# The front of a two-layer kernel: routing steps spread over the attention, outputs added by VectorE, a bf16 table, and no barrier before the experts

### What is the reference?

```python
xn = _layernorm(x)
# attention of layer 0: B, T, C = 4, 512, 512
att = softmax(where(mask, scores, -inf)); y = einsum('bhns,bhsd->bhnd', att, v)
a = y @ Wo + bo
# experts of layer 0: E, TOPK, H, I = 8, 2, 512, 1024
logits = SOFTCAP * tanh((xn @ w_gate) / SOFTCAP)
_, idx = top_k(softmax(logits), TOPK)          # weights = probs * mask
for e in range(E):
    h = silu(xn @ w1[e]) * (xn @ w3[e])
    out = out + h @ w2[e] * weights[:, e:e + 1]
x = x + a + out
```

### What does the change do?

Routing: the steps on VectorE (`pick`, `choose`, ranks, slots, tiles) are dealt to steps 3 to 9 instead of 2, 3, 5 and 7; the chain of seven additions for `upto` becomes one product with a triangular mask and one reduction. The one-hot matrices of the table are bf16, the token number is split into two halves that bf16 holds, and the table is a job at place C of step 14.

Outputs: `bo` is broadcast over the rows by a DMA and added to the residual by GpSimd ahead of time, so the fourth product of an output goes. VectorE adds all 16 outputs; before, it added eight, and ScalarE copied and GpSimd added the other eight. Outputs stand at other places.

Handover: there is no barrier between front and experts. The first rows are transposed after step 17, two weight splits and the split of the rows stand in steps 16 to 18, chunks 2 and 3 of the weights are asked for ahead of the last batch's output stores, and the first two up-projections stand behind the last output. The PSUM banks are ordered so that only `y_ps` shares its banks with the outputs. Two masks of the scores become one product.

```diff
+        SLOT = {..., (5, "C"): [("rank", 0, 0)], (14, "C"): [("table", 0, 0)]}
...
-            SLOT[(e, "A")] = [("back", b, 0)]
-            SLOT[(e, "C")] = [("out", b, 0)]
-            SLOT[(e + 1, "A")] = [("out", b, 1)]
-            SLOT[(e + 1, "C")] = [("out", b, 2)]
-            SLOT[(e + 2, "A")] = [("out", b, 3)]
+            SLOT[(e, "B" if b < BATCH - 1 else "A")] = [("back", b, 0)]
+            out_at = [(e + 1, "A"), (e + 2, "A"), (e + 3, "A"), (e + 4, "A")]
+            if b == BATCH - 2:
+                out_at = [(e + 1, "A"), (e + 1, "C"), (e + 2, "A"), (e + 2, "C")]
+            elif b == BATCH - 1:
+                out_at = [(e + 1, "A"), (e + 1, "B"), (e + 1, "C"), (e + 2, "A")]
+            for t, at in enumerate(out_at):
+                SLOT[at] = [("out", b, t)]
...   pool
-            def add_residual(n):
-                freed(eng, ("out", n // RT, n % RT))
+            def bias_residual(n):
                 eng.wait_ge(res_in[n % RT], 16 * (n // RT + 1))
-                eng.tensor_tensor(res[:, n % RT, :], outs[:], res[:, n % RT, :], ALU.add).then_inc(added, 1)
+                eng.tensor_tensor(res[:, n % RT, :], bo_rows[:], res[:, n % RT, :], ALU.add).then_inc(biased, 1)
...   sp
+            eng.dma_start(bo_rows[:], bo.rearrange(row_, o=1).to_broadcast([P, D])).then_inc(wo_in, 16)
             for n in range(NT):
-                if n % 2:
-                    eng.wait_ge(added, n // 2 + 1)
-                else:
-                    freed(eng, ("out", n // RT, n % RT))
+                if n == RT * LATE:
+                    early["next_chunks"](eng)
+                freed(eng, ("out", n // RT, n % RT))
                 eng.dma_start(dst_t[n], res[:, n % RT, :]).then_inc(stored[n % RT], 16)
...   act
-                    elif what == "out" and t % 2:
-                        ...
-                        free(nc.scalar.copy(outs[:], bank(job)), job)
-                if s in (NH, NH + 1):
-                    eng.wait_ge(s_done, RT * NH)
-                    early["split_hi"](eng, s - NH)
+                if s == NH:
+                    eng.wait_ge(s_done, 3 * NH)
+                    early["split_hi"](eng, 0)
+                elif s == NH + 2:
+                    early["first_hi"](eng)
+                    early["split_hi"](eng, 1)
...   dve
-                link(eng.tensor_copy(upto[:, 0:1], ntile[:, 0:1]))
-                for e in range(1, EXPERTS):
-                    link(eng.tensor_tensor(upto[:, e:e + 1], upto[:, e - 1:e], ntile[:, e:e + 1], ALU.add))
+                link(eng.tensor_tensor(steps[:], ntile[:].unsqueeze(1).to_broadcast(e2), up_to[:], ALU.mult))
+                link(eng.tensor_reduce(upto[:], steps[:], AX, ALU.add))
...
                     elif what == "out":
-                        n = RT * g + t
-                        if t % 2:
-                            continue
                         made(eng, job)
-                        eng.wait_ge(res_in[t], 16 * (g + 1))
+                        eng.wait_ge(biased, RT * g + t + 1)
                         free(eng.tensor_tensor(res[:, t, :], bank(job), res[:, t, :], ALU.add), job)
...
+                jobs(s, "A")
+                if s == NH + 2:
+                    early["first_lo"](eng)
                 jobs(s, "B")
-                if s == NH + 1:
-                    early["split_lo"](eng, 0)
+                if s == NH + 2:
+                    early["split_lo"](eng, 1)
...
             jobs(LAST - 1, "C")
-            early["split_lo"](eng, 1)
...   pe
-            def table(half):
-                ...
-                    last = eng.matmul(s_ps[:, 0, 0:SC], at_place[:, k, t, :], at_chunk[:, k, t, :],
-                                      start=(n == 0), stop=(n == TOPK * NT - 1))
+                    elif what == "table":
+                        eng.wait_ge(weighed, 2 * TOPK)
+                        for n in range(TOPK * NT):
+                            k, t_ = divmod(n, NT)
+                            eng.wait_ge(spread, n + 1)
+                            last = eng.matmul(o[:, 0:2 * SC], at_place[:, k, t_, :],
+                                              at_token[:, k, t_].rearrange("p h c -> p (h c)"),
+                                              start=(n == 0), stop=(n == TOPK * NT - 1))
...
-                        eng.matmul(o, otl[:, c], wo_hi[:], start=False, stop=False)
-                        last = eng.matmul(o, ones_r[:], bo_pair[:], start=False, stop=True)
+                        last = eng.matmul(o, otl[:, c], wo_hi[:], start=False, stop=True)
...
                 jobs(s, "C")
-                if s in (NH + 1, NH + 2):
-                    table(s - NH - 1)
+                if s == NH + 1:
+                    eng.wait_ge(exp_done, RT * NH)
+                    early["first_turned"](eng)
+            eng.wait_ge(tl_done, 2 * NH)
+            early["first_up"](eng, 0)
+            early["first_up"](eng, 1)
...   experts
+        x_ps = ps(st, "x_ps", [P, KC, SLOTS])
         up_ps = [[ps(st, f"up{w}_{q}", [P, CSUB * SLOTS]) for w in (1, 3)] for q in range(2)]
         y_ps = ps(st, "y_ps", [P, 2, D])
-        x_ps = ps(st, "x_ps", [P, KC, SLOTS])
...
+        def next_chunks(eng):
+            e = eng.value_load(tile_expert[0:1, 0:1], min_val=0, max_val=EXPERTS - 1)
+            for c in (2, 3):
+                eng.wait_ge(wlo_done, c - 1)
+                load(eng, e, c)
...   program
         for k, stage in enumerate(stages):
-            if k < LAST_BARRIER + 1:
-                begin(eng, k)
+            if k == 2:
+                begin(eng, 1)
             stage[name](eng)
-            if k < LAST_BARRIER:
+            if k == 1:
                 end(eng)
```

More of the change, by code:

```diff
@@ L273, in front_stage @@
         res = sb(st, "res_l0", [P, RT, D])
-        at_place = sb(st, "at_place", [P, TOPK, NT, P])
+        at_place = sb(st, "at_place", [P, TOPK, NT, P], BF16)
         at_chunk = sb(st, "at_chunk", [P, TOPK, NT, SC])
-        outs = sb(st, "out_rows_l0", [P, D])
+        at_token = sb(st, "at_token", [P, TOPK, NT, 2, SC], BF16)
+        found = sb(st, "found", [P, SC])
+        wo_hi = sb(st, "wo_hi", [P, D], F32R)
+        wo_lo = sb(st, "wo_lo", [P, D], F32R)
+        bo_rows = sb(st, "bo_rows", [P, D])
         s_ps = ps(st, "s_ps_l0", [P, 2, SEQ])
@@ L300, in front_stage @@
         r_step, chosen_done, tiles_done = (sem(n) for n in ("r_step", "chosen_done", "tiles_done"))
-        wh_step, placed, spread, added, weighed, table_done, token_done = (
-            sem(n) for n in ("w0_hi_step", "placed", "spread", "added", "weighed", "table_done", "token_done"))
+        wh_step, placed, spread, biased, weighed, token_done = (
+            sem(n) for n in ("w0_hi_step", "placed", "spread", "biased", "weighed", "token_done"))
         turned_done, turned_free = sem("turned_done0"), sem("turned_free0")
@@ L308, in front_stage @@
             LEAD += [("qkv", b, 2), ("qkv", b, 3)]
-        SLOT = {(2, "A"): [("q", 3, 0)], (2, "B"): [("k", 3, 0)], (5, "C"): [("rank", 0, 0)]}
+        SLOT = {(2, "A"): [("q", 3, 0)], (2, "B"): [("k", 3, 0)], (5, "C"): [("rank", 0, 0)], (14, "C"): [("table", 0, 0)]}
         for p in range(NH // 2):
@@ L361, in front_stage @@
         W_STEPS = 11
+        IOTAS = 9
         x_b = x.rearrange("b (t p) d -> b p t d", p=P)
@@ L440, in pool @@
             rope(0, 1)
-            eng.iota(token[:], pattern=[[P, NT]], base=0, channel_multiplier=1,
+            eng.iota(token[:, 0], pattern=[[P, NT]], base=0, channel_multiplier=0,
                      allow_small_or_imprecise_dtypes=True).then_inc(iota_done, 1)
+            eng.iota(token[:, 1], pattern=[[0, NT]], base=0, channel_multiplier=1,
+                     allow_small_or_imprecise_dtypes=True).then_inc(iota_done, 1)
+            eng.memset(up_to[:], 1.0).then_inc(iota_done, 1)
+            eng.wait_ge(iota_done, 3)
+            eng.affine_select(out=up_to[:], in_=up_to[:], compare_op=ALU.is_ge, fill=0.0, base=0,
+                              pattern=[[1, EXPERTS], [-1, EXPERTS]], channel_multiplier=0).then_inc(iota_done, 1)
             eng.iota(e_iota[:], pattern=[[0, NT], [1, EXPERTS]], base=0, channel_multiplier=0,
@@ L469, in place @@
                     eng.tensor_scalar(at_place[:, k, t, :], lane[:], place_f[:, k, t:t + 1], None, ALU.is_equal).then_inc(spread, 1)
-            def add_residual(n):
-                freed(eng, ("out", n // RT, n % RT))
+            def bias_residual(n):
                 eng.wait_ge(res_in[n % RT], 16 * (n // RT + 1))
-                eng.tensor_tensor(res[:, n % RT, :], outs[:], res[:, n % RT, :], ALU.add).then_inc(added, 1)
-            eng.wait_ge(iota_done, 6)
+                eng.tensor_tensor(res[:, n % RT, :], bo_rows[:], res[:, n % RT, :], ALU.add).then_inc(biased, 1)
+            eng.wait_ge(wo_in, 32)
+            for n in range(RT):
+                bias_residual(n)
+            eng.wait_ge(iota_done, IOTAS)
             eng.wait_ge(placed, 1)
```

(165 more changed lines are left out.)

64 lines of the change are left out of this document (20 added, 44 removed).

### Where does the old version spend its time?

The page is one execution under the profiler, slowest core; times in us unless marked ns, Lnnn a source line. Parts: engine busy times, 40 slices in busy tenths (PEclk is TensorE's granted clock), DMA queues, the critical chain, the costliest instruction groups (busy, mean ns, idle before and its releaser), DMA issues.

```text
span 1588.3 us, 25434 instructions
## 1 busy us (share of the span) xinstructions
PE 1462.1 (92%) x9236; PEld 1271.8 (80%) x9236; DVE 981.7 (62%) x1427; ACT 781.6 (49%) x1380; POOL 317.1 (20%) x341
## 2 busy tenths in 40 slices
PE   4879989889999999999999959989999999999997
PEld 4857779779999999999999947767777787877875
DVE  7577545546666566656656635554376667676684
ACT  2356535434444443444444334455376556565673
POOL 7614321065444453001000022220000000000000
PEclk9989979999999999999999979999999999999999
DMA  6744368857676657666666434543344345444531
GB/s 219 219 126 139 105 234 275 282 186 236 218 237 227 231 198 237 224 207 217 209 213 200 157 119 159 185 185 133 107 132 150 103 138 168 116 132 139 141 100 40
DMA packets 169019, 279.67 MB, mean 176 GB/s; under 512 B 10737, under 2 KB 94193, under 8 KB 166898
## 3 DMA queue, kind: packets, MB, share of 16 engines
q1 hardware_dynamic: 153954, 235.19, 46.3%
q0 software_dynamic: 9552, 33.04, 6.0%
q10 hardware_dynamic: 5440, 10.49, 1.7%
HBM read 218.38 MB, written 60.29 MB: 175 GB/s over the span
## 4 chain that ended last, share of the span: by engine, by line
PE 70%; DVE 11%; ACT 7%; DMA 6%; issue 4%; POOL 1%; SPq 0%; ACTq 0%; POOLq 0%; DVEq 0%
PE up L1442 25%; PE y_ps L1459 12%; PE pj_l L2167 11%; PE o_ps_l L2206 3%; PE t_ps_l L2197 3%; DMA x<-r_d 3%; PE mlp_ps L1777 2%; PE s_ps_l L2187 2%; DVE w_lo L1371 2%; ACT p_l L1989 2%; PE hid_ps L1759 2%; DMA w_raw<-in_L_ffn_w 2%; PE pj_l L989 2%; ACT w_hi L1315 1%; DVE nmax_l L2070 1%
## 5 line engine op out<-in xcount | busy, mean ns | idle before, releaser
L1442 PE MATMUL up<-xs_hi,w_hi 128*128 128x256 f32 x1280 | 360.6, 282 | 10.9 <-DVE w_lo L1371 8.1
L1442 PE MATMUL up<-xs_lo,w_hi 128*128 128x256 f32 x1280 | 359.3, 281 | 0.0
L1442 PE MATMUL up<-xs_hi,w_lo 128*128 128x256 f32 x1280 | 359.1, 281 | 0.0
L1371 DVE TENSOR_TENSOR w_lo<-w_raw,w_hi 128x3072 fp32r<-128x3072 f32 x80 | 272.1, 3401 | 119.9 <-ACT w_hi L1315 119.0
L1442 PEld LDWEIGHTS up<-xs_hi,w_hi 128*128 128x128 f32 x1280 | 242.9, 190 | 18.1 <-DVE w_lo L1371 11.3
L1442 PEld LDWEIGHTS up<-xs_lo,w_hi 128*128 128x128 f32 x1280 | 242.8, 190 | 2.7
L1442 PEld LDWEIGHTS up<-xs_hi,w_lo 128*128 128x128 f32 x1280 | 242.7, 190 | 0.0
L1315 ACT CAST w_hi<-w_raw 128x3072 fp32r<-128x3072 f32 x80 | 221.6, 2770 | 27.3 <-DMA w_raw<-in_L_ffn_w 13.6
L1989 ACT ACTIVATE p_l<-s_ps_l,nmax_l 128x512 f32<-128x512 f32 (+3 forms) x256 | 133.4, 527 | 93.0 <-DVE nmax_l L2070 90.6
L2070 DVE TENSOR_REDUCE nmax_l<-s_ps_l 128x1 f32<-128x512 f32 (+3 forms) x256 | 113.4, 485 | 91.3 <-PE s_ps_l L2190 90.4
L1336 ACT ACTIVATE silu<-up 128x512 f32<-128x512 f32 x80 | 48.0, 600 | 221.6 <-PE up L1442 221.6
(11 more groups left out here) (302 smaller groups left out, 2988.6 us busy)
## 6 DMA issues: line engine op xcount, KB each, us to landing
w_raw<-in_L_ffn_w SPq DMA_DIRECT2D x240, 512.0 KB, 4.6
q_stack<-q_moved SPq DMA_DIRECT2D x60, 256.0 KB, 4.4
k_stack<-k_moved SPq DMA_DIRECT2D x60, 256.0 KB, 4.5
q_moved<-q_hi_lo SPq DMA_DIRECT2D x20, 512.0 KB, 2.6
k_moved<-k_hi_lo SPq DMA_DIRECT2D x20, 512.0 KB, 4.2
y_d<-y_rows ACTq DMA_DIRECT2D x20, 512.0 KB, 3.3
xin<-in_L_attn_x SPq DMA_DIRECT2D x4, 1024.0 KB, 6.8
xn_d<-xin SPq DMA_DIRECT2D x4, 1024.0 KB, 4.8
```

The source lines that it names most:

```text
L1371: eng.tensor_tensor(wlo[s][:], raw[:, r, :], whi[s][:].bitcast(F32), ALU.subtract).then_inc(wlo_done, 1)
L1442: last = eng.matmul(up_ps[q][n][:, j * SLOTS:(j + 1) * SLOTS], w[s][:, at], v[:, k, :], start=(step == 0), stop=(step == 3 * KC - 1))
```

### How fast was the old version?

| | |
|---|---|
| median of 3 runs | 1586.46 us (1584.18 to 1586.64) |
| profiled execution | 1590.38 us, span 1588.3 us |
| PE / DVE / ACT / POOL busy | 1462.1 / 981.7 / 781.6 / 317.1 us |
| 120 to 160 us: PE, DVE, ACT busy, granted clock | 37.80, 28.61, 26.57 us, 0.91 |
| 160 to 200 us | 38.35, 22.25, 21.88 us, 0.91 |
| 200 to 240 us | 34.02, 19.53, 15.87 us, 0.79 |
| 240 to 280 us | 40.00, 23.46, 22.10 us, 1.00 |

### Did it help?

The kernel needs nearly the same time, 0.34% less.

| | before | after |
|---|---|---|
| median of 20 runs each | 1589.73 us (1584.18 to 1597.79) | 1583.97 us (1579.41 to 1590.78) |
| ratio of the times | | 0.9966, 95% interval 0.9954 to 0.9977 |
| profiled execution, its span | 1590.38, 1588.3 us | 1584.93, 1582.9 us |
| PE / DVE / ACT / POOL busy | 1462.1 / 981.7 / 781.6 / 317.1 us | 1449.4 / 992.3 / 777.0 / 332.4 us |

The kernel is faster, by 0.34% or 5.4 us (the medians differ by 5.8, the spans of the profiled executions by 5.4), and not by the 17.5 us forecast. The time lies outside the range (1555 to 1581).

A forecast was written before the change was run, and what follows sets the result against it. TensorE's order was taken to set the end at the handover from attention to experts. Savings of 12 + 3 + 4 + 2 less costs of 1.5 and 2 gave 17.5 us, so 1569 us, range 1555 to 1581.

The forecast's parts named there:

- 12 us at the handover from the attention to the experts: Between last attention values and first up-projection: 27.5 us shrink to 14.5 to 17, saving 10.5 to 13, taken as 12.
- 4 from exponentials: Inside the attention: TensorE waited 9.0 us for exponentials, behind ScalarE's copies for GpSimd; 4 us were counted back.
- 2 from spread routing: Inside the attention: spreading VectorE's routing steps was to save 2 us.
- 2 for eight more additions on VectorE: Inside the attention: eight more output additions on VectorE were to cost 2 us on the path.
- nothing from the later weight loads: Experts' weights: later loads start earlier, but no gain was counted for them.
- The strongest way to a slower kernel: Handover: two early weight chunks, 3 MB, delay the last residual and the first down-projection's banks; about 1592 us; slower: 0.06.

### Why was the prediction wrong?

The forecast was 17.5 us less, in four parts: 12 us at the handover from the attention to the experts, because the routing table (7.06 us) and the gap before the first up-projection go; 5.5 us net in the attention, 3 from fewer bias products, 4 from exponentials that no longer wait behind ScalarE's copies of outputs, and 2 from spread routing, less 1.5 for the table and 2 for eight more additions on VectorE; nothing from the lead; nothing from the later weight loads. Measured were 5.4 us: 6.4 at the handover, minus 6.7 in the attention, 4.9 in the first expert tiles, and 1.4 and minus 0.6 elsewhere.

**The main cause: the tile list moved from step 7 to step 9.** The tile list is a handful of small VectorE operations that say which expert each tile of rows belongs to; the steps are those of the attention's 22. The step of the prediction that failed is "spreading the routing steps gives 2 us". It gave no account of who runs beside these operations in their new place and who waits for their result. With the list alone put back to step 7 the attention fell from 107.7 to 97.9 us, below the 101.1 of the kernel before, and the kernel took 0.9902 of the time before instead of 0.9966, about 10 us less, of the 12.1 that were missing. Up to the 10th head the spreading did gain, 3.3 us, and with the list in step 7 this is gone again (54.9 us for the first nine steps between heads, as before); from the 10th to the 16th head the changed kernel took 44.0 us, the kernel before 33.1, the kernel with the list in step 7 31.0. Two things came with step 9.

First, a minimum over 24 elements a partition took 5.16 us instead of 0.18, and VectorE, ScalarE and TensorE stood behind it (the step between the 10th and 11th head took 10.5 us). It ended within 0.05 us of the end of GpSimd's four products of two SBUF arrays, in the changed kernel and in all four others that have the list in step 9. Written with two tensor operands the operation took 5.17 us as well; made before the products began it took 0.18. The Trainium skill, "SBUF — State Buffer", section "Who interferes with whom", says that a VectorE instruction with two SBUF inputs contends with a GpSimd instruction that reads SBUF, and that `tensor_scalar` can do so in a two-port mode, the loser being fully blocked; `tensor_reduce` does not on this chip. The trace agrees on all three: 5.17 us for the two-input form, 5.16 for `tensor_scalar`, and 0.35 us for the reduction that ran at 138.12 us, just after the products had begun. That the ports are the means is argued from the page; the runs show the overlap and that both ends agree.

Second, the first 3 MB of expert weights wait for the list, and the first output store stands behind them in the same queue, as it did before the change. They went from 131.7 to 145.2 us, so the store, the next residual's load, and GpSimd's addition to it followed late. GpSimd stood 16.8 us for that residual with half of the one-hot matrices not made, and VectorE waited 4.4 us for residuals in three waits. With the list back in step 7 both waits were gone. With GpSimd's order alone changed, matrices first, the attention was only 2.3 us shorter and no gain showed in the time (0.9968). By the steps of the heads, 3.0 us of the gain from the list in step 7 lie in the four steps up to the hold's end and 6.8 us in the five behind it. How much of this is the hold and how much the late loads is not shown, as no run parted the two: the hold also made the loads 5 us later, and behind it TensorE's granted clock was 0.67 from 140 to 150 us, where it was 1.00 with the list in step 7.

**The handover: right in kind, half in size.** Counted behind the attention values were one weight split on ScalarE and VectorE and four outputs, 14.5 to 17 us; measured were 21.0. The term left out is the other split of 3.4 us, which VectorE takes ahead of two additions of the third batch's outputs: TensorE waited 4.1 us for them. With that split put behind the additions the handover took 15.9 us, inside the forecast's range, and the kernel 0.9939 of the time before. With the second split moved as well, and the list in step 7, the handover took 14.5 us.

**The additions on VectorE were not the price.** With the tile list in step 7 the heads' steps between the 11th and the 14th took 5.2 us each, against 5.8 to 6.9 before, with all additions on VectorE instead of half of them.

**The 4 us from exponentials had the wrong reason.** The forecast put TensorE's waits of 9.0 us, the longest 4.1, behind ScalarE's copies of outputs. The longest ended at 120.48 us, 13 us before the first such copy, and stood behind VectorE's routing of 5.2 us, for which ScalarE waited 6.1 us; only 1.0 of the 9.0 us has a copy ahead of it. So this term and the 2 us for spread routing look like one gain counted twice; that is argued from these waits and not shown by a run. The wait grew to 11.1 us in the changed kernel and is 7.1 us with the list in step 7, 1.9 us less than before. There the attention is 3.1 us shorter than before, where 5.5 were forecast.

**Not counted: the first tiles gave 4.9 us.** 1.85 of them lie in the first two up-projections (13.39 to 11.54 us), which before began with some 20 products at 0.21 us apart, half the clock, and after the change with 4; the granted clock of 200 to 240 us rose from 0.79 to 0.87. The other 3 us lie in the weight loads: the slowest on the chain took 15.45 us instead of 18.49, and TensorE's wait behind it fell from 7.1 to 3.1 us. What brought this is not shown: earlier requests for chunks 2 and 3 would be a reason, but with all moves together and these requests one store later the slowest load took 15.63 us as well. With the list in step 7 the kernel is 15.6 us faster than before, which is near the 17.5 forecast, but partly by luck: 4.5 uncounted us of the first tiles then stand beside a handover that gives 7.4 us and not 12.

The strongest way to a slower kernel, as it was named, was that the early weight chunks hold up the last residual. That load did come late (GpSimd added to it at 214.9 us, 3.5 us behind the last output), but the two up-projections, until 223.0 us, hid it. Queueing behind weights did cost time, but in the middle of the attention.

### What carries over to other kernels?

Before a small operation is moved to spread a load, list who waits for its result, loads in a shared queue above all, and what GpSimd does in the new place. Here a 0.2 us operation took 5.2 us beside GpSimd's products of two SBUF arrays, and the loads that waited for it made every transfer queued behind them late. A wait should be followed to its end before it is put down to an engine: the one that was laid to ScalarE here led on to VectorE. When work is taken off the chain, add all work of the other engines that still stands ahead of the next link, not only the piece that the change moved.

### What did the runs show of the hardware?

A minimum on VectorE with all arrays in SBUF was held through all four of GpSimd's back-to-back products (5.16 us, one product being 1.39 us), not through one, in each of the five kernels that had the two side by side (5.16 to 5.18 us). Not every VectorE operation in SBUF was: a reduction took 0.35 us beside the first of these products, and with the list in step 7 a reciprocal took its usual 0.19 us beside the last.

The other way round GpSimd lost. While VectorE made an array of 1472 elements a partition from two SBUF inputs in its usual 1.68 us, from 131.91 us on, one of GpSimd's 16 one-hot matrices (at 132.06 us) took 2.00 us; the median of them is 0.60:

```profile
L470 POOL TENSOR_SCALAR at_place<-lane,place_f x16: 596/597/2004, 127.4 to 137.5; 128x128 bf16<-128x128 f32 x16
```

The 16 took 10.70 us; 16 more, without such an operation beside them, took 9.28 us in the kernel with GpSimd's order changed.
